# Experts of a vision tower: an fp32 first layer in two 64-row tiles, and gates broadcast by DMA, in place of three-part bf16 splits and a selection matmul

## The diff under test

- First layer: `w1` stays fp32, and the weights lie twice, in rows 0 to 63 and 64 to 127. The tokens are transposed once in fp32, two token tiles above each other. A step makes two fp32 matmuls of 256 columns, one in the upper and one in the lower 64 rows, into two banks.
- Second layer: for each step, two 64-column fp32 matmuls of 256 columns (one for each of the two token groups), into a bank of its own, in place of two of 512 columns for each pair of experts.
- Gates: transposed in one fp32 matmul, written to DRAM, and read back with one row broadcast to 64 partitions, in chunks of 4 experts. The `sel` matmul and its copy on ScalarE are gone.
- VectorE multiplies and GpSimd adds 256 columns in each step, in place of 512 for each pair. There are two buffers, counted by steps in place of pairs.
- All three-part splits of tokens, weights and gates in this phase are gone.
- The schedule: places of the side work shift, and `attn1` has 12 groups of maxima (36 maxima) ahead of its first step in place of 26 (52); the rest is found in its own steps.

```diff
-                for k, (x, w) in enumerate(((norm.xt12, 0), (norm.xt12, 1), (norm.xt13, 2))):
-                    r = pe.matmul(zb[:, s % 2, :], w1p[w][:, e, :],
-                                  x[b][:, 4 * half:4 * half + 4, :].rearrange("p t q -> p (t q)"),
-                                  start=(k == 0), stop=(k == 2))
+                for h in range(2):
+                    rows = slice(C * h, C * h + C)
+                    r = pe.matmul(pair(n)[:, h], w1[rows, e, :],
+                                  xt[b][rows, 2 * half:2 * half + 2, :].rearrange("p a q -> p (a q)"),
+                                  start=True, stop=True)
                 r.then_inc(z_ready, 1)
-                if s % 2:
-                    if b or p:
-                        pe.wait_ge(w_kept, b * PAIRS + p)
-                    pe.matmul(wb, sel[:, half, e // 2, :], gt[b][:].rearrange("p t q -> p (t q)"),
-                              start=True, stop=True).then_inc(w_ready, 1)
-                else:
-                    if p:
-                        second(b, p - 1)
-                    elif b:
-                        second(b - 1, PAIRS - 1)
+                if n >= 2:
+                    second(n - 2)
...
-        def second(b, p):
-
-            n = b * PAIRS + p
-            pe.wait_ge(relu_done, b * ENDS + (2 * p + 2))
+        def second(n):
+
+            _, e = place(n % ENDS)
+            pe.wait_ge(relu_done, n + 1)
             if n >= 2:
                 pe.wait_ge(yw_done, n - 1)
-            for k in range(2):
-                r = pe.matmul(yb[64 * k:64 * k + 64, p % 2, :], w2[:, 2 * p % E + k, :], hs[:, (2 * p + k) % 4, :],
+            for h in range(2):
+                r = pe.matmul(banks[C * h:C * h + C, Y_BANKS[n % 2], 0:256], w2[:, e, :], hs[:, n % 4, h, :],
                               start=True, stop=True, skip_group_check=True)
-            r.then_inc(yb_ready, 1)
+            r.then_inc(y_ready, 1)
...
+            elif what == "gates_out":
+                sp.wait_ge(gt_kept, b + 1)
+                for t in range(NT):
+                    into = gates_dram[b, t // 4, t % 2, :, t % 4 // 2]
+                    sp.dma_start(into, gt[b][E * t:E * t + E, :]).then_inc(gates_written, 16)
+            elif what == "gates_in":
+                half, c = arg
+                sp.wait_ge(gates_written, 16 * NT * (b + 1))
+                at = slice(CHUNK * c, CHUNK * c + CHUNK)
+                if b or half:
+                    sp.wait_ge(yw_done, b * ENDS + E * (half - 1) + CHUNK * (c + 1))
+                for h in range(2):
+                    rows = gates_dram[b, half, h, at].rearrange("e a q -> (e a q)").unsqueeze(0)
+                    sp.dma_start(gb_all[C * h:C * h + C, at].rearrange("p e x -> p (e x)"),
+                                 rows.broadcast_to([C, CHUNK * 2 * P])).then_inc(gates_read[half][c], 16)
...
-                a.activation(hs[:, s % 4, :], zb[:, s % 2, :], ACT.Relu, bias=b1[:, s % E:s % E + 1])\
-                 .then_inc(relu_done, 1)
-                if s % 2:
-
-                    p, m = s // 2, b * PAIRS + s // 2
-                    a.wait_ge(w_ready, m + 1)
-                    if m >= 2:
-                        a.wait_ge(yw_done, m - 1)
-                    a.activation(ws[:, p % 2, :], wb, ACT.Copy).then_inc(w_kept, 1)
+                a.activation(hs[:, n % 4], pair(n), ACT.Relu, bias=b1[:, e:e + 1]).then_inc(relu_done, 1)
...
+        def weigh(b, s):
+
+            n, (half, e) = b * ENDS + s, place(s)
+            if e % CHUNK == 0:
+                dve.wait_ge(gates_read[half][e // CHUNK], 32 * (b + 1))
+            dve.wait_ge(y_ready, n + 1)
+            if e > 2:
+                dve.wait_ge(added, b * 30 + 15 * half + e - 2)
+            elif e and n > 2:
+                dve.wait_ge(added, b * 30 + 15 * half)
+            into = yw[:, n % 2] if e else yt[b][:, half]
+            dve.tensor_tensor(into, banks[:, Y_BANKS[n % 2], 0:256], gb_all[:, e], ALU.mult).then_inc(yw_done, 1)
...
+                pool.tensor_tensor(yt[b][:, half], yt[b][:, half], yw[:, n % 2], ALU.add).then_inc(added, 1)
...
     def opening(b, ln_places, *places):
 
-        steps = ("scale", "x1", "turn0", "turn1", "logits", "top0", "top1", "top2", "top3", "gt")
+        steps = ("scale", "xt", "logits", "top0", "top1", "top2", "gt", "gates_out")
...
-MAXIMA_AT = (7, 9, 10, 11, 12, 13, 15, 16, 17, 17, 18, 19, 20, 21, 22, 24, 25, 26, 26, 27, 28, 30, 31, 31, 31, 31)
+MAXIMA_AT = (26, 27, 28, 29, 30, 31, 31, 31, 31, 31, 31, 31)
 PLAN0 = AttentionPlan(8, 8, True, early=28, parts=7, lead=5, fetched=(13, 15), begin=0, free=(4, 5, 6))
-PLAN1 = AttentionPlan(4, 16, False, early=52, parts=26, lead=3, fetched=(3, 10), begin=3, free=(4, 5))
+PLAN1 = AttentionPlan(4, 16, False, early=36, parts=12, lead=3, fetched=(3, 10), begin=0, free=(5,))
```

More of the change, by code:

```diff
@@ L854, in moe_phase @@
-    logit, logit2, hit, tmp = mem["logit"], mem["logit2"], mem["hit"], mem["tmp"]
-    gate, top, gparts, gt = mem["gate"], mem["top"], mem["gparts"], mem["gt"]
-    hs, ws, yw, yt = mem["hs"], mem["ws"], mem["yw"], mem["yt"]
-    y, ysq, ystat = mem["y"], mem["ysq"], mem["ystat"]
+    w1, b1, w2, b2, gw, gb, rev = (mem[n] for n in "w1 b1 w2 b2 gw gb rev".split())
+    gamma, beta, ident = mem["gamma"], mem["beta"], mem["ident"]
+    logit, logit2, hit, tmp = mem["logit"], mem["logit2"], mem["hit"], mem["tmp"]
@@ L859, in sem @@
+    gate, top, gt, xn, xt = mem["gate"], mem["top"], mem["gt"], mem["xn"], mem["xt"]
+    hs, yw, yt, gb_all, y, ysq, ystat = (mem[n] for n in "hs yw yt gates y ysq ystat".split())
+    mo = short[:, 0:4 * C]
+    CHUNK = 4
+    gates_dram = nc.dram_tensor("moe_gates_rows", [NB, 2, 2, E, 2, P], F32, kind="Internal").ap()
     def sem(n):
         return ctx.enter_context(nc.semaphore(f"moe_{n}"))
-    def adds(p):
-        return p - p // 8
-    s_const, s_w1, s_w2 = sem("const"), sem("w1_loaded"), sem("w2_loaded")
@@ L872, in moe_phase @@
-    mo_ready, y_done, h_done = sem("mo_ready"), sem("y_done"), sem("h_done")
+    gt_ready, gt_kept, gates_written = sem("gt_ready"), sem("gt_kept"), sem("gates_written")
+    gates_read = [[sem(f"gates_read{half}_{c}") for c in range(E // CHUNK)] for half in range(2)]
+    mo_ready, y_done = sem("mo_ready"), sem("y_done")
+    z_ready, relu_done, y_ready = sem("z_ready"), sem("relu_done"), sem("y_ready")
+    yw_done, added, h_done = sem("yw_done"), sem("added"), sem("h_done")
     y_step, yrstd_done, yn = sem("y_step"), sem("yrstd_done"), sem("yn")
-    small = ((gwf, "gw"), (b2f, "b2"), (gb, "gb"), (rev, "rev"), (b1, "b1"), (ii, "ii"), (gamma, "gamma"),
-             (beta, "beta"))
+    small = ((gw, "gw"), (b2, "b2"), (gb, "gb"), (rev, "rev"), (b1, "b1"), (gamma, "gamma"), (beta, "beta"))
@@ L876, in moe_phase, with pair, place @@
     NCONST = 16 * len(small)
+    def pair(n):
+        return banks[:, 2 * (n % 2):2 * (n % 2) + 2, 0:256]
+    def place(s):
+        return s // E, s % E
     def sync(sp):
@@ L887, in sync, with add @@
         return step
     def gpsimd(pool):
[L890 to L897, removed]
-        def step(what, b, arg):
[L900 to L907, removed]
+        def add(b, s):
+            n, (half, e) = b * ENDS + s, place(s)
+            if e:
+                pool.wait_ge(yw_done, n + 1)
+                if b * 30 + 15 * half + e > 1:
+                    pool.wait_ge(added, b * 30 + 15 * half + e - 1)
+                pool.tensor_tensor(yt[b][:, half], yt[b][:, half], yw[:, n % 2], ALU.add).then_inc(added, 1)
@@ L908, in step @@
+        def step(what, b, arg):
+            if what == "ln" and 4 in arg[1]:
                 norm.pool_ln(pool, item + b, arg[0])
@@ L912, in step @@
                 pool_rstd(pool, ystat[:, 2, s], ystat[:, 1, s], norm.mhalf[:], yrstd_done)
-            elif what == "x1":
-                norm.pool_split(pool, item + b, b)
-            elif what == "do" and arg % 2:
+            elif what == "do":
                 if arg > 1:
-                    add_pair(b, arg // 2 - 1)
+                    add(b, arg - 2)
                 elif b:
-                    add_pair(b - 1, PAIRS - 1)
+                    add(b - 1, ENDS - 2 + arg)
             elif what == "finish":
-                add_pair(NB - 1, PAIRS - 1)
+                for s in (ENDS - 2, ENDS - 1):
+                    add(NB - 1, s)
         return step
@@ L972, in step @@
                     pe.wait_ge(s_const, NCONST)
-                    pe.wait_ge(w_split, 12)
-                pe.wait_ge(norm.t_kept, 2 * b + 2)
                 misc.take(pe)
-                for t in range(NT):
-                    for k, (x, w) in enumerate(((norm.xt12, 0), (norm.xt12, 1), (norm.xt13, 2))):
-                        r = pe.matmul(short[:, E * t:E * t + E], x[b][:, t, :], gwp[:, w, :],
-                                      start=(k == 0), stop=(k == 2))
+                for a in range(4):
```

(100 more changed lines are left out.)

157 lines of the change are left out of this document (54 added, 103 removed).

## The program it belongs to

```python
h = tok(x, W)                                   # patches, DFT, projection to 64 channels
h = h + attn0(layernorm(h))                     # causal, 8 heads of 8
h = h + ffn(layernorm(h))                       # the experts: the part that is changed
h = h + attn1(layernorm(h))                     # 4 heads of 16
h = h + slice_attention(layernorm(h))

def ffn(x, gate_w, gate_b, w1, b1, w2, b2, gamma, beta):      # 1024 tokens per image, 64 channels
    gate_logits = x @ gate_w + gate_b                         # 16 experts
    topk_vals, topk_idx = top_k(gate_logits, 2)
    topk_w = softmax(topk_vals)
    h = relu(einsum('bsh,ehf->bsef', x, w1) + b1)             # w1: 16 x 64 x 128
    expert_out = einsum('bsef,efh->bseh', h, w2) + b2         # w2: 16 x 128 x 64
    moe = sum(topk_w * expert_out of the two chosen)
    y = x + moe
    return (y - mean(y)) / sqrt(var(y) + EPS) * gamma + beta
```

## The kernel as it stood

| | before |
|---|---|
| median of 3 runs, us | 582.0 (581.11 to 588.63) |
| profiled execution, span of its slowest core, us | 587.5 |
| PE busy over the span | 479.1 us (82%) |
| DVE busy | 367.6 us (63%) |
| ACT busy | 274.2 us (47%) |
| POOL busy | 138.4 us (24%) |
| chain that ended last, largest parts | PE 46%, DVE 26%, ACT 7%, issue 7% |

### Profiler output for the unedited kernel

How to read it: one execution, slowest core, us unless ns; L and a number is a source line. 1 busy time by engine, 2 the same in 40 slices (tenths; PEclk the granted TensorE clock), 3 DMA queues, 4 the chain that set the end, 5 groups by cost and what they waited for, 6 DMA issues and landing times.

```text
span 587.5 us, 7778 instructions; the slowest of 8 cores (570.7 to 587.5 us)
## 1 busy us (share of the span) xinstructions
PE 479.1 (82%) x2819; PEld 198.0 (34%) x2856; DVE 367.6 (63%) x765; ACT 274.2 (47%) x541; POOL 138.4 (24%) x123
## 2 busy tenths in 40 slices
PE   7870789963999899879977997769899989758986
PEld 3340333421535433323322332232324322324443
DVE  3340899778778954065836789458877752577711
ACT  0130124640555679647543443325665688535421
POOL 7120000366000030054363223212013030264300
PEclk9785688875789999999987999788999899989999
DMA  7531140033200000000003300021340000000000
GB/s 211 169 107 66 58 149 3 11 92 88 64 2 2 3 1 2 0 2 2 1 13 97 74 37 0 3 51 58 66 100 1 1 1 1 2 0 1 1 19 19
DMA packets 19494, 23.13 MB, mean 39 GB/s; under 512 B 7113, under 2 KB 17193, under 8 KB 18816
## 3 DMA queue, kind: packets, MB, share of 16 engines
q1 hardware_dynamic: 19168, 21.85, 13.2%
q0 software_dynamic: 288, 0.79, 0.5%
HBM read 15.66 MB, written 7.11 MB: 39 GB/s over the span
## 4 chain that ended last, share of the span: by engine, by line
PE 46%; DVE 26%; ACT 7%; issue 7%; SPq 6%; DMA 5%; POOL 4%; another core or an unknown queue 0%; ACTq 0%; DVEq 0%; POOLq 0%
DVE attn_mxp L739 9%; PE banks L607 8%; PE banks L631 8%; PE banks L645 7%; PE banks L1014 3%; PE banks L963 3%; ACT attn_probs L552 3%; DMA attn_ks<-attn_stack 3%; SPq L497 2%; PE banks L1434 2%; PE banks L1344 1%; DMA tok_x<-tok_x_dram 1%; PE banks L670 1%; SPq L464 1%; POOL norm_stat L73 1%
## 5 line engine op out<-in xcount | busy, mean ns | idle before, releaser
L739 DVE TENSOR_REDUCE attn_mxp<-banks 128x1 f32<-128x512 f32 (+3 forms) x320 | 178.6, 605 | 54.2 <-PE banks L610 30.2
L552 ACT ACTIVATE attn_probs<-banks 128x512 f32<-128x512 f32 (+3 forms) x320 | 151.8, 537 | 113.6 <-PE banks L648 64.4
L607 PE MATMUL banks<-attn_ks,attn_qs 99*128 99x512 bf16 (+4 forms) x311 | 111.3, 384 | 48.3 <-DMA attn_ks<-attn_stack 28.0
L645 PE MATMUL banks<-attn_qs,attn_ks 99*128 99x512 bf16 (+4 forms) x311 | 102.5, 374 | 10.4 <-ACT attn_probs L552 4.7
L631 PE MATMUL banks<-attn_probs,attn_v 128*32 128x512 f32 (+3 forms) x640 | 80.7, 578 | 1.2 <-ACT attn_ot L543 0.6
L607 PEld LDWEIGHTS banks<-attn_ks,attn_qs 128*128 128x128 bf16 (+1 forms) x320 | 31.9, 102 | 128.0 <-DVE attn_mxp L739 76.0
L944 ACT ACTIVATE moe_hs<-banks,moe_b 128x512 f32<-128x512 f32 x64 | 43.9, 688 | 56.5 <-PE banks L1014 53.8
L897 POOL TENSOR_TENSOR moe_yt<-moe_yt,moe_yw 128x512 f32<-128x512 f32 x28 | 35.6, 1270 | 107.3 <-DVE moe_yw L1061 106.7
L73 POOL TENSOR_TENSOR norm_stat<-norm_stat,norm_mhalf 128x4 f32<-128x4 f32 x16 | 16.3, 1027 | 181.4 <-DVE norm_stat L67 181.3
L1014 PE MATMUL banks<-norm_xt,moe_w1p 128*128 128x512 bf16 x181 | 54.9, 411 | 1.9 <-ACT attn_ot L543 1.0
L645 PEld LDWEIGHTS banks<-attn_qs,attn_ks 128*128 128x128 bf16 (+1 forms) x320 | 31.5, 103 | 65.6 <-ACT attn_probs L552 44.7
(11 more groups left out here) (203 smaller groups left out, 589.9 us busy)
## 6 DMA issues: line engine op xcount, KB each, us to landing
attn_stack<-attn_parts SPq DMA_DIRECT2D x14, 192.0 KB, 2.8
tok_x<-tok_x_dram SPq DMA_DIRECT2D x2, 1152.0 KB, 8.5
tok_x<-tok_x_dram SPq DMA_DIRECT2D x2, 1024.0 KB, 11.2
attn_stack<-attn_parts SPq DMA_DIRECT2D x14, 128.0 KB, 2.8
attn_qs<-attn_stack SPq DMA_DIRECT2D x8, 204.0 KB
attn_ks<-attn_stack SPq DMA_DIRECT2D x8, 204.0 KB
attn_qs<-attn_stack SPq DMA_DIRECT2D x4, 396.0 KB
attn_ks<-attn_stack SPq DMA_DIRECT2D x4, 396.0 KB
```

The costliest lines, as they stand in the source:

```text
L552: act_e.activation(probs[:, GH * slot + j, 0:w], scores_t[:, n % SCORES, 0:w], ACT.Exp, scale=SCALE).then_inc(exp_done, 1)
L607: r = pe.matmul(out[:, 0:w], qs[b][0:K, qt // QT, hh // PACK, P * (qt % QT):P * (qt % QT) + P], ks[b][0:K, kh, hh, 0:w], start=True, stop= ...
L645: r = pe.matmul(into, ks[b][0:K, kt // 4, h0 + j, P * (kt % 4):P * (kt % 4) + P], qs[b][0:K, qh, (h0 + j) // PACK, q0 - 512 * qh:512], sta ...
L739: dve.tensor_reduce(mxp[:, k % 4, j, qt % QT, kh:kh + 1], banks[:, plan.bank[n], 0:w], AX.X, ALU.max)\
```

## Expected

The prediction took TensorE to bound the expert steps. From 582 us it took 26 us saved and added 6 us for moved maxima, 10 us for stalls and 1 us for the gates: 573 us, range 554 to 598 us.

## Measured

Slower: a run takes 4.1% more time than it did.

| | before | after |
|---|---|---|
| median, us | 581.9 (581.11 to 588.63) | 609.8 (608.21 to 610.77) |
| after to before | | 1.041 [1.035, 1.0471] |
| profiled execution, span of its slowest core, us | 587.5 | 606.4 |
| PE busy | 479.1 us (82%) | 485.6 us (80%) |
| DVE busy | 367.6 us (63%) | 350.9 us (58%) |

Medians are over all runs, but ratios leave out the slow ones, in which the cores of one die show a lower granted clock and longer spans than those of the other (in one run of an experiment 617.6 us at a clock of 0.78 to 0.80, where the same kernel has a median of 585.3 us).

What follows compares the result with a forecast made beforehand.

Steps and rivals of the forecast that it cites:

- 16 maxima move into attn1: In attn1, where TensorE is nearly full: 16 row maxima move there at 0.37 us each, 6 us given back.
- TensorE saves 23 us, and 3 us of transposes and logits: Expert steps: 72 us of matmuls removed, 44 us first layer and 5 us second layer added; some 3 us more saved.
- forecast 0.68: Expert steps, first layer: about 0.68 us a step if the two 64-row tiles run side by side, 44 us for 64.
- not 72: Matmuls removed from TensorE's expert steps: 192 bf16 at 0.31 us, 59 us, and 32 selection at 0.40 us, 13 us.
- 10 us for the shorter buffers: Expert steps: second-layer buffers cover two steps, not pairs; VectorE's side work and 64 weighings, alternating tiles: 10 us lost, an estimate.
- The gates' trip through DRAM fits but for 1 us: Gates written to DRAM and read back: hidden behind the last attn0 steps except for 1 us.
- The strongest way to the other side, 64-row tiles that do not overlap, about 600 us: Expert steps: first layer costs 88 us, TensorE saves nothing, stalls and moved maxima remain; about 600 us in all.
- 88 + 5 - 72: Expert steps on TensorE: 88 us first layer without overlap, 5 us more for the second layer, 72 us of matmuls removed.
- The clock: TensorE in the expert steps: where it waits its clock falls too, to 0.77; no term of its own in the sum.

## Review

### Why the prediction was wrong

The main cause is the bank of the row maxima of `attn1`, 36 of which are made ahead, among the expert steps: a matmul on TensorE and a max-reduce on VectorE each. The change needs four of the eight PSUM banks for the first layer (two 64-row tiles, doubly buffered) and two for the second, all eight with the shared short bank and the maxima's, and so `attn1`'s early maxima were left with one bank in place of two. With one, a matmul and its reduce alternate, 1.40 us a maximum at half clock and 1.17 us at full clock, where two banks let VectorE reduce without a gap, 0.70 us. In the changed kernel, giving the maxima their second bank back, at the price of the second layer's second buffer in its last eight steps and with the schedule left as it is, took the ratio from 1.041 to 0.9965 [0.9918, 1.0012]. In the kernel before, taking that bank away and nothing else made it 1.058. Why a step's first layer needs two banks at once is stated by the Trainium skill, page "TensorEngine Tiling (Array Packing)", section "Restrictions and Gotchas": row tiles have to write to different PSUM banks. The change keeps to that, and no run here tried otherwise. That it holds two such pairs of banks, and so four, is its double buffering, a choice of the kernel; a single pair was not tried either.

The bank is not the whole miss. With two banks the changed kernel was level with the kernel before, about 580 us on the scale of its 581.9 us, and the prediction had 573 us: inside its range, but 7 us too low, and the sizes of its terms do not hold one by one.

Point by point, as the prediction (573 us, 554 to 598) put it:

- **What was given back: "16 maxima move into attn1", and nothing for the other 36.** This is the step that failed. The prediction counted the maxima that left the expert stage and took those that stayed as costing what they did. The diff showed `free=(4, 5)` becoming `free=(5,)`, and the timeline before showed VectorE reducing two maxima without a gap. They were not: on two cores that entered the stage with the same clock, the last eight steps of image 1 took 37.3 us more. Some of it is work moved there out of the steps ahead, which became 10.2 us shorter, so 27.1 us for image 1.
- **TensorE saves 23 us, and 3 us of transposes and logits.** The direction was right and the size was too large. The two 64-row tiles do run side by side, as forecast: a step's four first-layer instructions took 0.70 us at full clock, forecast 0.68. What was mis-sized is the removed work. Its 0.31 and 0.40 us a matmul were busy time by count over 250 to 390 us, where the granted clock was down to 0.77 in some stretches. In dense stretches at full clock, counted from start to start because the groups overlap, a pair of steps took 2.63 us before, 1.31 us a step, and a step takes 1.22 us now (the lines stand below): 0.1 us by 64 steps is 6 us, not 23. The removed matmuls come to 52 us there and not 72: 0.70 us a step for the three bf16 matmuls and 0.22 us for each selection matmul. The measured gain of the new experts with their shifted side work, both with two banks and the same plan of maxima, is 1.0114 to 0.9965, 9 us.
- **16 maxima in attn1, 6 us.** Somewhat low: `attn1` took 113.0 us before and 121.4 us after, 8.4 us more, with 5.9 us more of TensorE and 8.6 us more of VectorE. The stage grew by what VectorE got, and the prediction had taken TensorE's price.
- **10 us for the shorter buffers.** Near: in the expert steps of the changed kernel (core 6) TensorE waited 5.7 us for weighings and 4.0 us for GpSimd's sums, against 0.6 and 1.0 us before (core 2), 8.1 us more. How much of it comes from the buffers and how much from the shifted side work was not tested. The prediction left out that other waits of the kernel before would go: 5.4 us for relus and 3.3 us in which the profile shows nothing that it waited for. Most of the new experts' gain stands in image 0, 10.0 us shorter, of which 4.7 us are busy time of TensorE and 5.3 us its idle time. In image 1's steps 33 to 57 without maxima the new form gained nothing: 42.4 us with the new experts and 40.9 us with the old (in the kernel before, with the maxima moved out of these steps), both at a clock of 1.00.
- **The gates' trip through DRAM fits but for 1 us.** Nothing speaks against it: a chunk landed in a median of 4.2 us, and no wait for one stands among VectorE's.
- **The strongest way to the other side, 64-row tiles that do not overlap, about 600 us.** The side was right and the mechanism wrong; they overlap. Its sum was off as well: with 88 us for the first layer TensorE would have had 88 + 5 - 72 = 21 us more to do, not the same, and the terms then add up to 617 us.
- **The clock.** The prediction said that it falls where TensorE waits, and priced nothing by it. Where the 36 maxima stand together TensorE was busy 4.50 of 10 us and the clock 0.50, which added 0.22 us to each maximum, 8 us for 36 if all were paid so, an estimate. With the second bank back, TensorE's busy time in the last eight steps fell by 8.7 us.

The lines behind the second point, both at full clock: first a pair of steps of the kernel before (core 2, and the start of the next pair), then a step of after (core 6, and the start of the next).

```profile
241.06 1.08 PE L963 MATMUL banks<-moe_hs,moe_w 128*64 128x512 f32 x4
242.07 0.82 PE L1014 MATMUL banks<-norm_xt,moe_w1p 128*128 128x512 bf16 x3
242.73 0.38 PE L1021 MATMUL banks<-moe_gt,moe_sel 128*128 128x512 bf16 x1
242.95 0.81 PE L1014 MATMUL banks<-norm_xt,moe_w1p 128*128 128x512 bf16 x3
243.69 1.08 PE L963 MATMUL banks<-moe_hs,moe_w 128*64 128x512 f32 x4
```

```profile
243.70 0.70 PE L1008 MATMUL banks<-moe_xt,moe_w 64*128 64x256 f32 x4
244.33 0.65 PE L962 MATMUL banks<-moe_hs,moe_w 128*64 128x256 f32 x4
244.91 0.70 PE L1008 MATMUL banks<-moe_xt,moe_w 64*128 64x256 f32 x4
```

From start to start the second layer takes 1.01 us for a pair before and 0.58 us for one step after: half the columns cost more than half the time, 0.15 us a pair.

### What to carry to other kernels

Count the PSUM banks of a change, and ask of each bank that it takes who had it: a producer and a consumer that share one bank alternate, and the price is the sum of their times in place of the longer of the two (here 1.17 us at full clock in place of 0.70 us). Buffers belong on the bill like instructions do, also those of a phase that the change is not about. And take the price of removed work from a dense stretch at the same granted clock as the price of what replaces it, from start to start and not by durations, which overlap.

### What the runs showed that I had not expected

- One number (`free=(4, 5)` to `free=(5,)`) cost the otherwise unchanged kernel 5.8%, no less than it cost with 36 maxima together at the end (1.0114 to 1.0568, 4.5%; the intervals are about 1% to either side). With one bank no difference shows between 52 maxima among the expert steps and 36 at their end (1.0579 and 1.0568).
- The alternation brought the lower clock with it: where TensorE was busy 4.50 of 10 us its granted clock was 0.50, and its matmul took 0.61 in place of 0.39 us, which made each turn longer still. In the changed kernel's last eight expert steps the mean clock was 0.56, and with two banks it was 0.74 in the same steps.
- Two 64-row fp32 tiles of 256 columns (four instructions) took 0.70 us, near the 0.65 us of two 64-column tiles of the same size, and the two groups in turn came to 1.22 us a step, with no gap between them in the trace.
